# Ternary weights made in twelve slots of the block-scaled feed-forward instead of in the tokens' attention

### What does this kernel compute?

```python
def _L0_ffn_ref(x, w_gate, w_up, w_down):       # block-scaled ("mx") feed-forward
    gate = _mx_linear(x, w_gate)
    up = _mx_linear(x, w_up)
    inter = jax.nn.silu(gate) * up
    return _mx_linear(inter, w_down)

def bit_linear(x, w, b):                        # of the last feed-forward
    ...
    gamma_w = jnp.clip(jnp.mean(jnp.abs(w)), 1e-05, None)
    w_dq = jnp.clip(jnp.round(w / gamma_w), -1.0, 1.0) * gamma_w
    ...

x = x + jnp.tanh(g_xattn[0]) * _L0_xattn_ref(_layernorm(x, axis=-1), ctx_2048, ctx_2048, ...)
x = x + jnp.tanh(g_ffn[0]) * _L0_ffn_ref(_layernorm(x, axis=-1), L0_ffn_w_gate, L0_ffn_w_up, L0_ffn_w_down)
x = x + jnp.tanh(g_xattn[1]) * _L1_xattn_ref(_layernorm(x, axis=-1), ctx_2048, mask_SxS2_bc0, mask_BxS2_bk0, ...)
x = x + jnp.tanh(g_ffn[1]) * _L1_ffn_ref(_layernorm(x, axis=-1), ...)
```

### What was edited?

The twelve chunks are made in slots -4 to 2 and 26 to 30 of the block-scaled feed-forward: a load into one of two new buffers, the raising at the end of the slot on ScalarE, and one slot later both the clamp and the removal of the constant on GpSimd, behind the deviation of the next tile. Attention over tokens loses its chunks. The ternary weights are allocated before this feed-forward, and the raised constant is one column instead of two.

```diff
@@ -926,7 +926,9 @@
             keep(T - 1)
-def mx_ffn(nc, x_in, x_out, weights, ident_in, gate_in):
+def mx_ffn(nc, x_in, x_out, weights, ident_in, gate_in, later, ternary, gammas):
...
@@ -941,6 +943,10 @@
     FB, XB = F // BLOCK, N // BLOCK
     LEAD = 3
     LIMIT = 7.5 / 64
+    M = len(ternary)
+    CHUNKS, CW = later.shape[0], later.shape[2]
+    PER = CHUNKS // M
+    CHUNK_SLOTS = (-4, -3, -2, -1, 0, 1, 2, T - 6, T - 5, T - 4, T - 3, T - 2)
     with ExitStack() as ctx:
         m = Scope(nc, ctx, "fmx")
         ident_f = m.sb("ident_f", [P, P], F32)
...
@@ -965,13 +971,15 @@
         wide = m.sb("wide", [P, F + N], BF16)
         iq = [m.sb(f"iq{i}", [P, F + N], BF16) for i in range(2)]
         iT = m.sb("iT", [P, FC, P], BF16)
+        raw = [m.sb(f"raw{i}", [P, CW], F32) for i in range(2)]
+        magic = m.sb("magic", [P, 1], F32)
         ps_g = [m.ps(f"ps_g{i}", [P, W], F32) for i in range(2)]
         ps_u = [m.ps(f"ps_u{i}", [P, W], F32) for i in range(2)]
         ps_t = m.ps("ps_t", [P, KC, P], BF16)
         ps_i = [m.ps(f"ps_i{i}", [P, FC // 2, P], BF16) for i in range(2)]
         ps_d = m.ps("ps_d", [P, N], F32)
         names = """const halved ready tanh bnst aggr eps pow shift xn mag power flip inv
-            trx xev up act prod scaled clip cast wide iq tri iev down res turn""".split()
+            trx xev up act prod scaled clip cast wide iq tri iev down res turn rawld0 rawld1 raised clamped tern""".split()
         s = {n: m.sem(n) for n in names}
         s_x, s_xr, s_st = ([m.sem(f"{n}{i}") for i in range(2)] for n in ("xload", "xrld", "store"))
         block = m.block()
...
@@ -1010,6 +1018,10 @@
         def uses(h, par, d):
             return h + (par + d) // 2 + 1
+        def chunk_of(t):
+            return CHUNK_SLOTS.index(t) if fixed(t) and t in CHUNK_SLOTS else None
         def slots(eng, slot):
...
@@ -1027,6 +1039,14 @@
                 sp.dma_start(x_t[t][:], tile(xv, t)).then_inc(s_x[t], 16)
             sp.dma_start(ident_f[:], ident_in).then_inc(s["const"], 16)
             sp.dma_start(tg[:], row(gate_in).broadcast_to([P, 1])).then_inc(s["const"], 16)
+            def load_chunk(i):
+                if i >= 2:
+                    sp.wait_ge(s["tern"], i - 1)
+                sp.dma_start(raw[i % 2][:], later[i]).then_inc(s[f"rawld{i % 2}"], 16)
+            load_chunk(0)
+            load_chunk(1)
             def slot(t, h, par):
                 if has(t - 3):
...
@@ -1039,6 +1059,9 @@
                 if has(t + 6):
                     sp.wait_ge(s["xn"], t + 5)
                     sp.dma_start(x_t[par][:], tile(xv, t + 6)).then_inc(s_x[par], 16)
+                i = chunk_of(t - 1)
+                if i is not None and i + 2 < CHUNKS:
+                    load_chunk(i + 2)
             slots(sp, slot)
             for i in range(2):
...
@@ -1104,6 +1127,7 @@
         @block.scalar
         def _(act):
             act.wait_ge(s["const"], 32)
+            act.wait_ge(s["halved"], 1)
             nc.scalar.activation(tg[:], tg[:], ACT.Tanh).then_inc(s["tanh"], 1)
             def keep_x(t, par):
...
@@ -1142,6 +1166,12 @@
                 until(act, "iq", sets(t - 1))
                 nc.scalar.nop().then_inc(s["turn"], 1)
                 nc.scalar.activation(ib[:, part(t)], i8[:, part(t)], ACT.Copy).then_inc(s["cast"], 1)
+            def raise_chunk(i):
+                k = i // PER
+                act.wait_ge(s[f"rawld{i % 2}"], 16 * (i // 2 + 1))
+                nc.scalar.activation(raw[i % 2][:], raw[i % 2][:], ACT.Identity, bias=magic[:],
+                                     scale=gammas[:, M + k:M + k + 1]).then_inc(s["raised"], 1)
             def slot(t, h, par):
                 if has(t):
...
@@ -1162,11 +1192,14 @@
                     cast(t - 1)
                 if has(t + 4):
                     normalise(t + 4, par)
+                if chunk_of(t) is not None:
+                    raise_chunk(chunk_of(t))
             slots(act, slot)
         @block.vector
         def _(dve):
+            nc.vector.memset(magic[:], MAGIC)
             nc.vector.memset(half[:], -0.5).then_inc(s["halved"], 1)
             dve.wait_ge(s["const"], 32)
             dve.wait_ge(s["tanh"], 1)
...
@@ -1277,11 +1310,25 @@
                 nc.gpsimd.nop().then_inc(s["turn"], 1)
                 nc.gpsimd.tensor_scalar(shift[:], mv[:, 0:1], rstd[:], -1.0, ALU.mult, ALU.mult).then_inc(s["shift"], 1)
+            def settle_chunk(i):
+                k, c = i // PER, i % PER
+                flat = ternary[k][:].rearrange("p k n -> p (k n)")
+                pool.wait_ge(s["raised"], i + 1)
+                nc.gpsimd.nop().then_inc(s["turn"], 1)
+                nc.gpsimd.tensor_scalar(raw[i % 2][:], raw[i % 2][:], MAGIC + 1.0, MAGIC - 1.0, ALU.min, ALU.max
+                                        ).then_inc(s["clamped"], 1)
+                pool.wait_ge(s["clamped"], i + 1)
+                nc.gpsimd.nop().then_inc(s["turn"], 1)
+                nc.gpsimd.tensor_scalar(flat[:, CW * c:CW * c + CW], raw[i % 2][:], -MAGIC, 1.0, ALU.add, ALU.mult
+                                        ).then_inc(s["tern"], 1)
             def slot(t, h, par):
                 if has_set(t - 1):
                     scale(t - 1, 1 - par)
                 if has(t + 4):
                     deviation(t + 4)
+                if chunk_of(t - 1) is not None:
+                    settle_chunk(chunk_of(t - 1))
             slots(pool, slot)
...
@@ -1690,12 +1734,6 @@
              ("q", 2, 0, (6, 7)), ("q", 2, 1, (8, 9)), ("m", -1, 0, (10, 11)), ("s", 1, 0, (12,)),
              ("m", -1, 1, (13, 14))]
     stack_q, stack_k, od_dram, rec_dram = scratch
-    M = len(ternary)
-    CHUNKS = later.shape[0]
-    PER = CHUNKS // M
-    CW = later.shape[2]
-    FULL = (0, 1, 2, B - 3, B - 2, B - 1)
-    EACH = CHUNKS // len(FULL)
     with ExitStack() as ctx:
         m = Scope(nc, ctx, "c")
...
@@ -1788,10 +1823,6 @@
         def pair(b, t):
             return (b + 1, t - EARLY) if t >= EARLY else (b, t + SLOTS - EARLY)
-        def chunks_of(b):
-            return [EACH * FULL.index(b) + i for i in range(EACH)] if fixed(b) and b in FULL else []
         def nth(kind, b, c):
...
@@ -1918,12 +1949,6 @@
             def store(b):
                 after("m_free", 2 * b + 2)
                 sp.dma_start(chunks(x_out, b), xr[:]).then_inc(s["store"], 16)
-            def load_chunk(i):
-                if i < 2:
-                    after("wsplit", 4)
-                after("tern", i - 1)
-                sp.dma_start(raw[i % 2], later[i]).then_inc(s[f"rawld{i % 2}"], 16)
             def step(b, par):
                 first = fixed(b) and b == -1
...
@@ -1945,9 +1970,6 @@
                     residual_in(b - 1)
                 if has(b):
                     values_out(b, 0)
-                if fixed(b) and b == 0:
-                    for i in range(2):
-                        load_chunk(i)
                 if has(b + 1) and not first:
                     stack(b + 1, 1, 1 - par)
                 if has(b + 3) and not (fixed(b) and b == -3):
...
@@ -1965,9 +1987,6 @@
                     values_out(b, 2)
                 if has(b + 2):
                     write_q(b + 2, 1)
-                for i in chunks_of(b):
-                    if i + 2 < CHUNKS:
-                        load_chunk(i + 2)
             steps(sp, step)
             store(B - 1)
...
@@ -2153,28 +2171,10 @@
                 nc.scalar.activation(pt[t % 2][:], ps_s[:].rearrange("p e (r n) -> p (e r) n", n=S), ACT.Exp,
                                      scale=SCALE).then_inc(s["ex"], 1)
-            def raise_chunk(i):
-                k = i // PER
-                act.wait_ge(s[f"rawld{i % 2}"], 16 * (i // 2 + 1))
-                nc.scalar.activation(raw[i % 2], raw[i % 2], ACT.Identity, bias=magic[:, 0:1],
-                                     scale=gammas[:, M + k:M + k + 1]).then_inc(s["raised"], 1)
-            def keep_chunk(i):
-                k, c = i // PER, i % PER
-                act.wait_ge(s["clamped"], i + 1)
-                flat = ternary[k][:].rearrange("p k n -> p (k n)")
-                nc.scalar.activation(flat[:, CW * c:CW * c + CW], raw[i % 2], ACT.Identity, bias=magic[:, 1:2]
-                                     ).then_inc(s["tern"], 1)
             def step(b, par):
-                made = chunks_of(b)
                 for t in range(SLOTS):
                     if has(b):
                         exponentials(b, t)
-                    if made and t in (6, 10):
-                        raise_chunk(made[(t - 6) // 4])
-                    if made and t in (11, 15):
-                        keep_chunk(made[(t - 11) // 4])
                     if t == 0 and has(b - 1):
                         values_copy(b - 1, 3)
                     if t in (2, 3) and has(b + 2):
...
@@ -2374,14 +2372,7 @@
                 nc.gpsimd.tensor_tensor(xr[:], xr[:], bo[:].unsqueeze(1).broadcast_to([P, TC, N]), ALU.add
```

(28 more changed lines are left out.)

### What did one profiled run look like?

The page is one execution under the profiler, slowest core; times in us unless marked ns, Lnnn a source line. Parts: engine busy times, 40 slices in busy tenths (PEclk is TensorE's granted clock), DMA queues, the critical chain, the costliest instruction groups (busy, mean ns, idle before and its releaser), DMA issues. The chain is left out here.

```text
span 2858.3 us, 52873 instructions
## 1 busy us (share of the span) xinstructions
PE 2437.0 (85%) x15769; PEld 966.9 (34%) x15840; DVE 2024.6 (71%) x4111; ACT 1760.0 (62%) x2502; POOL 1363.8 (48%) x1231
## 2 busy tenths in 40 slices
PE   3899999999995356999993888999999863899998
PEld 0222222222221132444442333333333310455554
DVE  3888888888881696888865755767676630788885
ACT  1578787887874466888871554545454551566675
POOL 6667677676621233555532234242424221566664
PEclk9999999999997688999997998999999986899999
DMA  4456566575632541222214445444444442122121
GB/s 125 115 143 168 145 166 153 153 167 143 163 84 80 189 169 48 63 63 66 63 52 131 130 143 140 124 136 124 137 128 130 127 114 86 45 66 62 62 63 49
DMA packets 271998, 322.83 MB, mean 113 GB/s; under 512 B 39856, under 2 KB 182896, under 8 KB 268528
## 3 DMA queue, kind: packets, MB, share of 16 engines
q1 hardware_dynamic: 271856, 321.18, 39.6%
HBM read 208.29 MB, written 95.42 MB: 106 GB/s over the span
## 5 line engine op out<-in xcount | busy, mean ns | idle before, releaser
L588 DVE TENSOR_REDUCE a_mx<-a_ps_m 128x2 f32<-128x1024 f32 x512 | 620.9, 1222 | 142.8 <-PE a_ps_m L416 141.3
L506 ACT ACTIVATE a_pt<-a_ps_s 128x512 f32<-128x512 f32 x1024 | 556.5, 598 | 178.2 <-PE a_ps_s L430 174.5
L2270 DVE CUSTOM_DVE_ANT_0 c_ps_m<-c_ps_m,c_hide 128x256 f32<-128x256 f32 x1024 | 402.7, 456 | 249.5 <-PE c_ps_m L2049 224.4
L2153 ACT ACTIVATE c_pt<-c_ps_s 128x1024 f32<-128x1024 f32 x256 | 261.7, 1022 | 293.7 <-PE c_ps_s L2066 293.3
L430 PE MATMUL a_ps_s<-a_qst,a_kst 49*128 49x512 f16 x1024 | 266.3, 390 | 16.3 <-ACT a_pt L506 12.5
L440 PE MATMUL a_ps_o<-a_pt,a_vt 128*32 128x512 f32 x2048 | 275.8, 610 | 0.8 <-ACT a_pt L506 0.4
L416 PE MATMUL a_ps_m<-a_kst,a_qst 48*128 48x512 f16 x1024 | 235.6, 388 | 8.8 <-DVE a_mx L588 8.7
L1646 POOL TENSOR_TENSOR fint_it<-fint_g,fint_v 128x512 f32<-128x512 f32 x128 | 162.9, 1273 | 141.8 <-ACT fint_g L1487 106.2
L1266 POOL TENSOR_TENSOR fmx_it<-fmx_it,fmx_inv 128x2560 f32<-128x2560 f32 (+2 forms) x35 | 144.8, 4136 | 172.6 <-DVE fmx_inv L1204 172.5
L430 PEld LDWEIGHTS a_ps_s<-a_qst,a_kst 49*128 49x128 f16 x1024 | 73.1, 93 | 370.9 <-ACT a_pt L506 348.1
L2079 PE MATMUL c_ps_o<-c_pt,c_vt 128*32 128x256 f32 x2048 | 167.8, 400 | 6.2 <-ACT c_od L2142 5.7
(11 more groups left out here) (228 smaller groups left out, 4931.2 us busy)
## 6 DMA issues: line engine op xcount, KB each, us to landing
a_values<-a_od SPq DMA_DIRECT2D x64, 256.0 KB, 2.3
c_values<-c_od SPq DMA_DIRECT2D x64, 256.0 KB, 2.9
a_qst<-a_stack_q SPq DMA_DIRECT2D x192, 64.0 KB, 4.5
a_kst<-a_stack_k SPq DMA_DIRECT2D x192, 64.0 KB, 4.9
mw_chunk<-L_ffn_w SPq DMA_DIRECT2D x12, 1024.0 KB, 4.9
c_qst<-c_stack_q SPq DMA_DIRECT2D x192, 64.0 KB, 3.6
a_x_t<-x SPq DMA_DIRECT2D x16, 512.0 KB, 5.6
a_c_t<-ctx SPq DMA_DIRECT2D x16, 512.0 KB, 5.0
```

The lines of the kernel that those rows point to most:

```text
L506: nc.scalar.activation(pt[k % 2][:, 2 * pr + e, :], ps_s[e][:], ACT.Exp, scale=SCALE).then_inc(s["ex"], 1)
L588: nc.vector.reduce_max(mx[:, qc, c, :, j % PR], ps_m[r % 2][:], axis=AX.X).then_inc(s["red"], 1)
L2153: nc.scalar.activation(pt[t % 2][:], ps_s[:].rearrange("p e (r n) -> p (e r) n", n=S), ACT.Exp, scale=SCALE).then_inc(s["ex"], 1)
L2270: last = nc.vector.tensor_tensor_reduce(at, at, hide[par][:, qc, :], 1.0, HIDE, ALU.add, ALU.max, mx[:, qc, c, e, j % PR:j % PR + 1])
```

### What were the times without the change?

| what | us |
| --- | --- |
| median of 3 runs (lowest, highest) | 2855.42 (2855.06, 2858.69) |
| profiled execution, its own time | 2860.09 |
| its span in the profile | 2858.3 |
| scalings of GpSimd (L1266) ahead of the full slots, starts | 1097.40, 1101.64, 1104.89 |
| the same in steady slots, starts | 1357.62, 1369.75, 1381.95 |
| idle of ScalarE in such a slot, in order | 0.55, 1.13, 0.71 |
| copying one chunk back on ScalarE (L2166) | 1.99 to 2.00 |
| granted TensorE clock 1640 to 1660, 1660 to 1680 | 0.93, 0.77 |
| granted clock 1700 to 1720, 1720 to 1740 | 0.91, 0.74 |
| granted clock 1880 to 1900 | 1.00 |

### What was predicted before the run?

The prediction saw the tokens' attention bound by a chain of score matmuls, ScalarE's exponentials and VectorE's maxima with little slack. 35 us gained less 14 in the feed-forward made 21 us faster: 2834 us, range 2812 to 2853.

### What happened to the run time?

Run time went down by 0.75%.

The kernel after takes 2834.39 us (median of 4 runs, 2828.37 to 2838.97) against 2855.24 us before (median of 4, 2852.88 to 2858.69). The ratio is 0.9925, with a 95% interval of 0.9902 to 0.9947, which is 21 us less. The profiled execution took 2838.97 us.

A forecast was written before the change was run, and what follows sets the result against it.

The forecast's parts named there:

- main step: Tokens' attention: ScalarE's two raisings and two copies back between exponentials make 8.2 us of a chunk step's up to 10.0.
- two terms: Whole kernel: about 35 us taken away in the tokens' attention, and 14 us added in the block-scaled feed-forward.
- the larger term: Tokens' attention: 5 to 7 us back for each of six chunk steps, about 35 us, mostly charged to ScalarE.
- What a chunk step of the tokens' attention costs: Tokens' attention: step 2 with chunks 58.95 us against 48.95 without, so up to 10.0 us more.
- Who costs it: Tokens' attention: ScalarE's two raisings (2.08 us each) and two copies back (about 2.0 each), 8.2 us between exponentials.
- rival for a slower end: GpSimd holds up VectorE (eight slots 3 us each, start 20); attention, bound by TensorE and DMA, returns 15; 2884 us; slower 0.06.
- How much comes back: Tokens' attention: 5 to 7 us for each of the six steps that make chunks, about 35 us together.
- The steady slots of the feed-forward: Block-scaled feed-forward, slots 0 to 30: chunk work fits idle time, eight chunks cost 0 to 1 us each, about 4.
- The chunks ahead of slot 0: Block-scaled feed-forward's start: four chunks don't hide, given GpSimd's order and the buffers' turn; some 10 us before the first product.

### Why the time came out as forecast although its main step was wrong

The time was predicted as 2834 us and measured as 2834.39 us, 21 us less than before. That the sum held was luck: two terms were too small on opposite sides, stretches whose code did not change took 11 us more in the profiled execution, and the cause named for the larger term was wrong.

- **What a chunk step of the tokens' attention costs.** It was put at up to 10.0 us in step 2, from 58.95 us against 48.95, the mean of the three steps behind it. For step 2 that held: it takes 49.11 us now. But the first of those three steps was not free of the chunks' cost either: it took 52.25 us before and takes 47.34 now.
- **Who costs it.** The prediction put 8.2 us of it down to ScalarE's own four operations between the exponentials. This step failed. With those operations put back alone the kernel took 2826.28 us, not more than the 2834.39 of the kernel after, and the first four steps 186.8 us against 186.6 (the stretch from step 13 on 179.8 against 175.1). The main cause of the gain is the loads: with the twelve loads of 1 MB put back alone, and nothing that uses them, the kernel took 2855.58 us, the time of before (2854.72 in the same session), and the first four steps 214.0 us of the 217.7 of before. They stood in the queue ahead of the last quarter of a sequence's values. With the loads put back, the gather that waits for that quarter was issued 10.8 us behind it instead of 3.7 (10.5 in the kernel before), VectorE stood 7.5 us at the reciprocal behind it, and the clock granted in such a step was 0.88 to 0.89 instead of 0.97. With the same loads earlier in the step these four steps took 189.9 us and the kernel 0.9949 of before. The prediction charged the loads nothing in the attention, and its rival for a slower end counted transfers as a bound that would stay, where they were what left.
- **How much comes back.** 5 to 7 us for each of the six steps, 35 in all, was too small. Steps 0 to 4 lost 31.1 us, namely 9.2, 7.1 and 9.8 us in the three steps with chunks and 4.9 in the one behind them, for which nothing had been set down. The stretch from step 13 to the next stage lost 21.0, which makes 52.1 together. The profiled execution shows 45 for the stage, since the steps between, whose code is unchanged, took 5.5 us more and the stretch up to step 0 took 1.4 more. Put back alone, the loads bring 27.4 and 8.8 us into the two stretches. ScalarE's and GpSimd's operations, each waiting for the other, bring 8.6 and 3.8, though the kernel's time with them, 0.9937 of before, can't be told from the 0.9925 without. The shares don't add up: they overlap in the first stretch (36.0 us against 31.1) and leave 8.4 of 21.0 open in the second. There a load of the kernel before also waited 7.0 us until a chunk was copied back, a wait which no run put back.
- **The steady slots of the feed-forward.** That a raising of 2.08 us and two passes of 1.89 us fit into the idle time was right where only engine time counts: the steady slots still take 11.77 and 12.56 us by turns. For the written-out slots 4 us were set down, and 5.8 were measured between the first and the last residual, 1.2 in the first slots and 4.6 in the last. What costs there was not in the sum, only in its rival, by the trace (no run took it alone): GpSimd's passes and VectorE's operations hold each other up. A rescale takes 2.90 us instead of 1.48 and a clip 3.13 instead of 1.49, and from slot 28 on, where no deviation precedes the pass, clip and pass meet in every slot that has a chunk. Where the clip is 1.64 us longer the residuals follow each other 1.6 us later than before (13.12 instead of 11.53 us). "SBUF — State Buffer" of the Trainium skill, in "Who interferes with whom", states that GpSimd shares a pair of ports with VectorE, that the later instruction stands until the earlier is through, and that a VectorE operation with two inputs in SBUF meets a GpSimd read there. The trace agrees for the rescale: GpSimd's pass ends 1.57 us behind the rescale's start, and the rescale is 1.42 us longer than in a steady slot.
- **The chunks ahead of slot 0.** 10 us were predicted, for GpSimd's order and the turn of two buffers, and 13.9 measured up to the first residual. That GpSimd's order sets the pace there was right, and the size a little low: with three of those four chunks moved behind the last slots the first residual came 9.1 us earlier and the kernel took 0.9882 of before instead of 0.9925. The turn of the buffers made ScalarE wait only twice, 1.5 and 1.6 us. Part of the rest is 1.1 us more of waiting for the first constants.

So the feed-forward cost 19.7 us, not 14, and the attention gave back 52 us where its code changed, not 35. The difference of 32 would make a faster kernel than the one measured. Of the 11 us between it and the measured 21, the profiled execution shows 4.5 lost before the stage begins, 1.4 up to step 0 and 5.5 in the middle steps, all in unchanged code. Why those middle steps swing by some 17 us from one profile to the next was not tried.

### What carries over to other kernels?

Before a slow step is charged to the work that was added to it, look at what that work's transfers stand in front of: a load that nobody waits for can delay a store whose landing starts a chain, and moving it a few lines in the queue's program may be worth nearly as much as taking it out. Work that is put into idle time of one engine should be checked against the other engine's instructions in the same moments, and against the first slots, where there is no idle time to hide in. A forecast that hits the number is no proof of its terms.

### What was not expected of the hardware?

Two loads of 1 MB in front of a store of 256 KB set the next gather from 3.7 to 10.8 us behind that store, while some 7.5 us more of ScalarE's work in each of three steps cost 0.2 us over the first four (186.8 against 186.6). The granted clock was 0.97, 0.97 and 1.00 in steps 1 to 3 of the kernel after and 0.91, 0.88 and 0.93 before. In the run with the loads alone TensorE was busy for 1.15 us of the 5 us ahead of the late gather, and the granted clock in the next 5 us was 0.50, the lower of its two levels: part of the loss is its matmuls at that level. GpSimd's second pass took 1.90 us where VectorE was reducing and 2.91 us where it met VectorE's clip, which itself took 3.13 us instead of 1.49.
